# Turning q, k, x1 and three weights in squares of 32 on VectorE instead of in squares of 128 on TensorE

**Trace summary.** The page is one execution under the profiler, slowest core; times in us unless marked ns, Lnnn a source line. Parts: engine busy times, 40 slices in busy tenths (PEclk is TensorE's granted clock), DMA queues, the critical chain, the costliest instruction groups (busy, mean ns, idle before and its releaser), DMA issues.

```text
span 1698.3 us, 35146 instructions
## 1 busy us (share of the span) xinstructions
PE 1667.2 (98%) x12506; PEld 1485.5 (87%) x12506; DVE 844.9 (50%) x1650; ACT 669.3 (39%) x1277; POOL 382.3 (23%) x266
## 2 busy tenths in 40 slices
PE   7999999999999999999999999999999999999999
PEld 6999999988888888887888777788889999999998
DVE  6878788863333333345777767611112332333342
ACT  5676767662433334334554555312122121111110
POOL 0020303032121411233333433311212221111110
PEclk9999999999999999999999999999999999999999
DMA  8896867642232232334443333333436536333241
GB/s 277 268 286 214 244 213 241 224 160 101 99 123 99 102 109 99 111 99 139 126 148 119 111 112 137 111 139 140 156 131 140 143 103 125 97 108 116 89 123 51
DMA packets 176067, 243.46 MB, mean 143 GB/s; under 512 B 86492, under 2 KB 102876, under 8 KB 175460
## 3 DMA queue, kind: packets, MB, share of 16 engines
q1 hardware_dynamic: 175972, 242.15, 45.4%
HBM read 178.90 MB, written 63.20 MB: 143 GB/s over the span
## 4 chain that ended last, share of the span: by engine, by line
PE 94%; DMA 2%; ACT 1%; issue 1%; DVE 1%; SPq 0%; ACTq 0%; DVEq 0%
PE acc L810 56%; PE acc L668 14%; PE wps L810 7%; PE xps L926 2%; PE xps L647 2%; PE xps L795 2%; PE xps L909 2%; PE xps L784 2%; PE xps L740 2%; PE wps L715 2%; PE wps L647 1%; PE wps L657 1%; DMA cT_d<-cT_sb 1%; DMA x_in<-in_x 1%; PE xps L638 1%
## 5 line engine op out<-in xcount | busy, mean ns | idle before, releaser
L810 PE MATMUL acc<-w_hi,act_hi 128*128 128x512 f32 (+1 forms) x1280 | 499.4, 390 | 3.5 <-DVE c_sum L1191 1.4
L810 PE MATMUL acc<-w_lo,act_hi 128*128 128x512 f32 (+1 forms) x1280 | 488.8, 382 | 0.0
L810 PE MATMUL acc<-w_hi,act_lo 128*128 128x512 f32 (+1 forms) x1280 | 488.6, 382 | 0.0
L1445 POOL TENSOR_TENSOR act_lo<-act_raw,act_hi 128x1024 fp32r<-128x1024 f32 x91 | 229.7, 2524 | 775.7 <-ACT act_hi L1011 775.7
L668 PE MATMUL acc<-wc,x_st 128*128 x2048 | 306.6, 296 | 1.7 <-DVE wc L1162 1.1
L810 PEld LDWEIGHTS acc<-w_hi,act_hi 128*128 128x128 f32 x1280 | 241.2, 188 | 51.0 <-issue 6.2
L810 PEld LDWEIGHTS acc<-w_hi,act_lo 128*128 128x128 f32 x1280 | 241.0, 188 | 45.7
L810 PEld LDWEIGHTS acc<-w_lo,act_hi 128*128 128x128 f32 x1280 | 241.6, 189 | 42.1
L668 PEld LDWEIGHTS acc<-wc,x_st 128*128 128x128 f32 x2048 | 267.1, 188 | 7.8 <-issue 3.9
L1279 DVE TENSOR_SCALAR nat<-acc 128x512 f32<-128x512 f32 x64 | 44.3, 692 | 246.5 <-PE acc L810 246.5
L1439 POOL TENSOR_TENSOR c_sum<-c_sum,c_part 128x256 f32<-128x256 f32 x64 | 66.1, 1033 | 305.8 <-DVE c_sum L1191 305.8
(11 more groups left out here) (153 smaller groups left out, 2425.5 us busy)
## 6 DMA issues: line engine op xcount, KB each, us to landing
wc_raw<-in_L_cond_weight SPq DMA_DIRECT2D x128, 256.0 KB, 4.2
x_tr<-xT_d SPq DMA_DIRECT2D x96, 256.0 KB, 3.7
act_raw<-cT_d SPq DMA_DIRECT2D x48, 512.0 KB, 3.9
gl_st<-g_d SPq DMA_DIRECT2D x64, 136.5 KB, 2.7
x_in<-in_x SPq DMA_DIRECT2D x32, 256.0 KB, 4.4
xT_d<-x_tr SPq DMA_DIRECT2D x32, 256.0 KB, 3.7
cT_d<-cT_sb SPq DMA_DIRECT2D x64, 128.0 KB, 3.7
w_raw<-in_L_attn_w_qkv SPq DMA_DIRECT2D x16, 512.0 KB
```

The source lines that it names most:

```text
L810: last = nc.tensor.matmul(dst, a[:, u, k, :], w[:, k, cols], start=(k == 0 and n == 0), stop=(close and k == KC - 1 and n == 2))
L1445: nc.gpsimd.tensor_tensor(act_lo[:, u, :, :], act_raw[:, u, :, :], act_hi[:, u, :, :].bitcast(F32), ALU.subtract).then_inc(act_lo_ready[u], 1)
```

**Starting point.**

| | before |
|---|---|
| median of 3 runs | 1699.8 us (1699.34 to 1700.87) |
| the profiled execution | 1700.1 us, span 1698.3 us |
| TensorE (PE) busy | 1667.2 us, 98% |
| TensorE's weight loads (PEld) busy | 1485.5 us, 87% |
| VectorE (DVE) busy | 844.9 us, 50% |
| ScalarE (ACT) busy | 669.3 us, 39% |
| GpSimd (POOL) busy | 382.3 us, 23% |
| granted clock of TensorE | 0.998 of full speed |
| DMA, mean over the span | 143 GB/s; the fastest of 40 slices ran at 286, the first at 277 |
| DMA packets | 176067, of them 86492 under 512 B |

**Computes.**

```python
def block(x, ...):
    c   = einsum('bsi,boi->bso', x, w_cond[ids_expert])        # a 1024x1024 weight for each sequence
    qkv = clip(c @ w_qkv.T, -8, 8)
    q, k, v = split(qkv, 3)
    q = layernorm(q) * q_w + q_b;  k = layernorm(k) * k_w + k_b
    # 32 heads of 32: causal softmax with a linear bias by distance
    x1  = x + attention(q, k, v) @ w_out.T
    h   = x1 @ w_base.T + b_base + (x1 @ A[id].T) @ Bw[id].T    # low-rank adapter of the sequence
    out = h @ W_ffn.T + b_ffn + routed low-rank part of h        # the rank is picked by a gate
    return x1 + out
```

**Change tried.**

- q, k and x1: VectorE transposes the tile's 1024 columns in squares of 32x32, in SBUF. The result is not yet the turned tile: within each group of 32 partitions the squares lie where they were. It is stored as rows of 1024. The loads of a later phase (four for each tile, one for each 32 partitions) put the squares into their places, in runs of 32 elements (128 bytes).
- For q and k the scale and bias of the layer norm become two products of VectorE over the 1024 columns, with one column of weights for each square; their weights are loaded by 16 loads instead of 4.
- The weights of k, v and the feed-forward (W): the loads (four a block, runs of 128 bytes) place the squares, and VectorE transposes them into the PSUM banks in which TensorE used to leave them. In phases Q and K it does so ahead of the odd tiles' work, in O behind it. The output weight (O), the attention output and the last 68 rows (feed-forward A and gate) stay with TensorE.
- Each weight block is loaded in the step of its own pair of tiles, where it used to be loaded in the step before.

```diff
@@ tensors @@
-    tr_d = {Q: dram("qT_d", True), K: dram("kT_d", True), V: dram("attT_d", True),
-            O: dram("x1T_d", True)}
+    tr_d = {Q: dram("qT_d", False), K: dram("kT_d", False), V: dram("attT_d", True),
+            O: dram("x1T_d", False)}
@@ over_phases @@
                 before(p)
                 main(p, 0, 0, 0)
-                prep(p, 0)
+                if p != O:
+                    prep(p, 0)
                 if p != Q:
                     tail(p - 1, NT - 1, PAIRS - 1, 1)
+                if p == O:
+                    prep(p, 0)
...
                 pair(PAIRS - 2)
-                main(p, NT - 1, PAIRS - 1, 1)
                 if p == O:
                     prep(p, KC)
+                main(p, NT - 1, PAIRS - 1, 1)
@@ SyncE @@
-                    sp.dma_start(ln_cols[:, n, :], (q_w, q_b, k_w, k_b)[n].rearrange("(k p) -> p k", p=P)).then_inc(cols_in, 16)
+                    for a in range(NB):
+                        sp.dma_start(ln_cols[a * SQ:(a + 1) * SQ, n, :],
+                                     (q_w, q_b, k_w, k_b)[n].rearrange("(m j) -> j m", j=SQ)).then_inc(cols_in, 16)
+
+            def load_squares(dst, rows, loaded):
+
+                for b, part in enumerate(rows):
+                    sp.dma_start(dst[b * SQ:(b + 1) * SQ, :].rearrange("i (k a j) -> i k a j", k=KC, a=NB), part).then_inc(loaded, 16)
...
-                if i == STEPS - NT:
-                    load_w(K, 0)
...
-                    sp.dma_start(w_raw[:, :], w_rows[p][bass.ds(b * P, P), :]).then_inc(w_loaded, 16)
+                    squares = w_rows[p][bass.ds(b * P, P), :].rearrange("(a i) (k b j) -> b i k a j", i=SQ, k=KC, j=SQ)
+                    load_squares(w_raw[:, :], [squares[n, :, :, :, :] for n in range(NB)], w_loaded)
...
+                if p == F:
+                    load_squares(act_raw[:, u, :, :].rearrange("p k n -> p (k n)"), turned_tile(tr_d[O], t), act_loaded[u])
+                    return
...
+            def turned_tile(src, t):
+
+                squares = src[bass.ds(t, 1), :, :].rearrange("o (a j) (k b i) -> b j (o k) a i", j=SQ, k=KC, i=SQ)
+                return [squares[n, :, :, :, :] for n in range(NB)]
...
-                    sp.dma_start(aux[:, n, :], src[bass.ds(t, 1), :, :, :].rearrange("a p k n -> p (a k n)")).then_inc(loaded, 16)
+                    load_squares(aux[:, n, :], turned_tile(src, t), loaded)
...
             def prep(p, b):
-                if not (isinstance(b, int) and b >= KC - 1):
-                    load_w(p + 1, b + 1)
-                elif p == O:
-                    if b == KC - 1:
-                        load_w(G, KC)
-                else:
-                    load_w(p + 2, 0)
+                load_w(p + 1, b)
@@ TensorE @@
             def prep(p, b):
-                turn_w(p + 1, b)
+                if p == V or isinstance(b, int) and b == KC:
+                    turn_w(p + 1, b)
...
-                for k in range(KC):
-                    last = nc.tensor.transpose(xps[(a, b)[k // 4]][:, k % 4 * P:(k % 4 + 1) * P], nat[:, u, k * P:(k + 1) * P], ident[:, :])
-                last.then_inc(turned[u], 1)
@@ ScalarE, tail @@
-                if p in (Q, K):
-                    for k in range(KC):
-                        last = nc.scalar.activation(tr_sb[:, u, k, :], xps[2 * u + k // 4][:, k % 4 * P:(k % 4 + 1) * P], ACT.Identity,
-                                                    scale=ln_cols[:, 2 * p, k:k + 1], bias=ln_cols[:, 2 * p + 1, k:k + 1])
@@ VectorE @@
+            def turn_out(p, i, u):
+
+                dve.wait_ge(tr_stored[u], 16 * uses(p, i) + 1)
+                nc.vector.transpose(tr_sb[:, u, :, :].rearrange("p k n -> p (k n)"), nat[:, u, :]).then_inc(turned[u], 1)
+                if p == O:
+                    dve.wait_ge(turned[u], uses(p, i) + 2)
+                    dve.sem_inc(tr_ready[u], 1)
+
+            def turn_w(p, b):
+
+                dve.wait_ge(w_loaded, 16 * loads(p, b))
+                for h in range(2):
+                    dve.wait_ge(w_lo_ready[h], blocks(p, b))
+                    nc.vector.transpose(wps[h][:, :], w_raw[:, h * 512:(h + 1) * 512]).then_inc(w_turned[h], 1)
+
             def main(p, t, i, u):
...
+                if p in (Q, K) and isinstance(t, int) and t == 0:
+                    turn_w(p + 1, 0)
+                if p in (Q, K) and u == 1 and not (isinstance(t, int) and t == NT - 1):
+                    turn_w(p + 1, i + 1)
                 if p in (Q, K):
...
+                    dve.wait_ge(nat_ready[u], uses(p, i) + 1)
+                    turn_out(p, i, u)
+                    squares = tr_sb[:, u, :, :].rearrange("p k (b i) -> p (k b) i", i=SQ)
+                    for n, op in enumerate((ALU.mult, ALU.add)):
+                        dve.wait_ge(turned[u] if n == 0 else ln_scaled, (uses(p, i) + 2) if n == 0 else NT * p + t + 1)
+                        col = ln_cols[:, 2 * p + n, :].unsqueeze(2).to_broadcast([P, KC * NB, SQ])
+                        nc.vector.tensor_tensor(squares, squares, col, op).then_inc(tr_ready[u] if n else ln_scaled, 1)
...
                 if p == O:
...
+                    turn_out(p, i, u)
...
             def prep(p, b):
+                if p == O and not (isinstance(b, int) and b == KC):
+                    turn_w(p + 1, b)
                 split_w(p + 1, b)
```

More of the change, by code:

```diff
@@ L45, in adaln_attention_ffn @@
     HC = KC // 2
+    SQ = 32
+    NB = P // SQ
     PASSES = 2 * QUARTERS
@@ L104, in adaln_attention_ffn @@
         ids_pack = sb("ids_pack", [1, B // PACK], I32)
-        ln_cols = sb("ln_cols", [P, 4, KC])
+        ln_cols = sb("ln_cols", [P, 4, KC * NB])
         eps_col = sb("eps_col", [P, 1])
@@ L211, in adaln_attention_ffn @@
         acc_free = [sem(f"acc_free{c}") for c in range(3)]
-        stats_step, var_ready, std_ready = (sem(n) for n in ("stats_step", "var_ready", "std_ready"))
+        stats_step, var_ready, std_ready, ln_scaled = (sem(n) for n in ("stats_step", "var_ready", "std_ready", "ln_scaled"))
         nat_ready, turned, tr_ready, tr_stored = (sem2(n) for n in ("nat_ready", "turned", "tr_ready", "tr_stored"))
@@ L344, in acts_in @@
             adapters = sum(t % 2 == u and t <= last for t in ADAPTER_TILES)
-            return 16 * (uses(p, i) + 1 + (P // RANK - 1) * adapters)
+            return 16 * (uses(p, i) + 1 + (P // RANK - 1) * adapters + ((NB - 1) * (i + 1) if p == F else 0))
         def blocks(p, b):
@@ L354, in loads @@
         def loads(p, b):
-            if p < O:
-                return KC * (p - 1) + b + 1
-            return KC * (p - 1) + 4 * (b + 1) if p == O else KC * (p + 2) + b + 1
+            return 4 * blocks(p, b) + (1 if isinstance(b, int) and b == KC else 4)
         block = ctx.enter_context(nc.Block())
@@ L370, in load_columns @@
             def load_columns(n):
-                with nc.allow_non_contiguous_dma(reason="layer norm weights by column"):
-                    sp.dma_start(ln_cols[:, n, :], (q_w, q_b, k_w, k_b)[n].rearrange("(k p) -> p k", p=P)).then_inc(cols_in, 16)
+                with nc.allow_non_contiguous_dma(reason="layer norm weights by square"):
+                    for a in range(NB):
[4 more added lines that the diff above has]
+                    sp.dma_start(dst[b * SQ:(b + 1) * SQ, :].rearrange("i (k a j) -> i k a j", k=KC, a=NB), part).then_inc(loaded, 16)
             def load_block(g):
@@ L580, in prep @@
             def prep(p, b):
-                if not (isinstance(b, int) and b >= KC - 1):
-                    load_w(p + 1, b + 1)
-                elif p == O:
-                    if b == KC - 1:
-                        load_w(G, KC)
-                else:
-                    load_w(p + 2, 0)
+                load_w(p + 1, b)
             def tail(p, t, i, u):
                 sp.wait_ge(tr_ready[u], uses(p, i) + 2)
-                sp.dma_start(tr_d[p][bass.ds(t, 1), :, :, :].rearrange("a p k n -> p (a k n)"),
-                               tr_sb[:, 1 if p == V else u, :, :].rearrange("p k n -> p (k n)")).then_inc(tr_stored[u], 16)
+                dst = (tr_d[p][bass.ds(t, 1), :, :, :].rearrange("a p k n -> p (a k n)") if p == V
+                       else tr_d[p][bass.ds(t, 1), :, :].rearrange("a p d -> p (a d)"))
+                sp.dma_start(dst, tr_sb[:, 1 if p == V else u, :, :].rearrange("p k n -> p (k n)")).then_inc(tr_stored[u], 16)
             def tail_last(t, i, u):
@@ L766, in scores_all @@
             def scores_all(t, i, u):
-                pe.wait_ge(q_loaded, 16 * t + 16)
-                pe.wait_ge(k_loaded, 16 * t + 16)
+                pe.wait_ge(q_loaded, 16 * NB * (t + 1))
+                pe.wait_ge(k_loaded, 16 * NB * (t + 1))
                 if isinstance(t, int) and t == 0:
@@ L891, in prep @@
             def prep(p, b):
-                if p == Q and isinstance(b, int) and b == 0:
-                    for w in range(2):
-                        pe.wait_ge(cT_ready[w], QUARTERS * PAIRS + 1)
-                turn_w(p + 1, b)
```

(50 more changed lines are left out.)

**After the run.** Run time went down by 1.2%.

| | before | after |
|---|---|---|
| median | 1700.2 us (1699.3 to 1700.9, 4 runs) | 1682.4 us (1674.3 to 1684.0, 4 runs) |
| ratio to before | | 0.988, 95% interval 0.9855 to 0.9904 |
| the profiled execution | 1700.1 us, span 1698.3 us | 1680.9 us, span 1679.1 us |
| TensorE busy | 1667.2 us, 98%, 12506 matmuls | 1619.1 us, 96%, 11930 matmuls |
| VectorE busy | 844.9 us | 1060.7 us |

What follows compares the result with a forecast made beforehand. The prediction took TensorE, busy for 98% of the span, to bound the kernel: 1699.8 - 62.6 (transposes removed) + 14 (VectorE stalls 3, phase V 8, column loads 3) = 1651 us, 8 times in 10 between 1634 and 1690.

Steps and rivals of the forecast that it cites:

- 14 us in all: Sum of the added costs: 3 us of VectorE stalls, 8 us in phase V, 3 us of first-stage column loads.
- TensorE sheds 72 turns of 0.87 us, 62.6 us.: 48 tiles (q, k, x1) and 24 weight blocks each lose one TensorE turn of eight transposes, 62.6 us, all on the chain.
- VectorE has room for the added work, 9.8 us of 11.2, at a price of about 3 us.: Phase q: VectorE's work per tile, at most 9.8 us, fits beside 11.2 us of products; 3 us allowed for stalls.
- two terms of 1.3 us: Last two terms of VectorE's sum per tile, 3.6 + 3.6 + 1.3 + 1.3 = 9.8 us.
- the price of one product: VectorE's elementwise passes of 1024 columns: about 1.2 us each, if they go like the 1.22 us full-width product.
- w_out comes about 1 us late in each of 8 pairs of phase V (v and the attention), 8 us.: Phase V: loads ahead of w_out's turn overfill the time from the scores' end, stalling about 1 us per pair, 8 us.
- 13.5 against 12.3: Phase V, per pair: activations, q and k, w_out and latency fill 13.5 us; 12.3 us lie between scores' end and w_out's turn.
- The late fetch was priced in phase V alone.: w_out, no longer fetched a pair ahead, adds 3.3 us to phase V's loads, part of its 8 us stall.
- Twelve more loads of norm weights may cost 3 us.: Crowded first stage: twelve more column loads of layer norm weights may cost 3 us.

**Why the forecast had the direction right and the size wrong.**

The main cause, outright: the transposes taken from TensorE were worth what was forecast, and about 41 us of it were given back by two things that the turning can do without. The weight blocks are fetched a pair of tiles too late (28 us), and the layer norm weights are loaded element by element (13 us). The forecast had put 14 us in all against the transposes; the measured price was about 45 us. With the norm weights loaded as rows the kernel took 1669.7 us, and with the weight blocks also fetched a pair ahead, in phase O excepted, it took 1641.6 us, against 1682.4 us for the change as it is and 1700 to 1702 us before.

Point by point:

- *TensorE sheds 72 turns of 0.87 us, 62.6 us.* Right. TensorE has 576 matmuls less, 72 x 8, and the kernel with both repairs (norm weights as rows, weight blocks ahead except in phase O) is 60.5 us ahead of the kernel before in the profiled executions and 60.6 us by the medians.
- *VectorE has room for the added work, 9.8 us of 11.2, at a price of about 3 us.* Right in kind, half the size. The transposes of 1024 columns took 1.25 us, as assumed. The two products with the norm weights took 2.0 us each on average and not 1.2 (127.5 us for 64), so VectorE was done with a tile just as the next one was ready. The sum of 9.8 also has two terms of 1.3 us that were not worked out; in the trace a tile gets one of them, the turn of a weight block or its split. With 4.3 us for the two products a tile comes to 10.4 us, so 9.8 was near partly by luck. With norm weights as rows and every block fetched ahead, leaving the two products out took 6.0 us off. The step that failed is the price of one product, taken from a row in which VectorE began first and GpSimd's subtraction beside it was the one that grew longer; beside the long products of the changed kernel the subtraction had begun first.
- *w_out comes about 1 us late in each of 8 pairs of phase V (v and the attention), 8 us.* Right in mechanism, too small. TensorE waited 13.4 us in 7 waits for the output weight (w_out), 1.9 us each. The forecast's own terms left 1.2 us a pair, 13.5 against 12.3, which it rounded down. It added up the DMA time of q and k (6.7 us) and of w_out (3.3 us) and 1.5 us of latency. On the chain stood SyncE's issue: 7.1 us for the eight loads of q and k, 3.1 us for the four of w_out, and then 3.3 us until the last had landed, 13.3 us from 897.06 to 910.33. So q and k were near, and w_out with its latency was the term too small, 6.4 us against 4.8. Between 1030 and 1035 TensorE was busy for 3.0 of 5 us at a granted clock of 0.60, so a wait also costs some time at the lower clock. With the norm weights as rows, the profiled stretch from V's tile 1 to O's tile 1 went 19.5 us better with the blocks ahead than without (6.9 us gained on the kernel before, against 12.6 lost).
- *The late fetch was priced in phase V alone.* This is the step that failed most. It also opens phases Q and O (the products for q and the output projection) with a wait: VectorE has to turn the first block ahead of the first clip, and the block is issued at 395.5 and lands at 402.3, so TensorE stands for 6.2 us. At the start of O the block landed at 1103.2, and VectorE's turn, the copy and the split of the activations followed one another until TensorE ran at 1108.8. The forecast looked at the steady pairs and not at the first block of a phase. That a phase start alone can pay for it shows in the old kernel with nothing changed but the fetch: 13 us slower, 1715.4 against 1702.2. In its profile, 18.7 us behind, 12 us came at the starts of Q, V and O and none between the pairs of V.
- *Twelve more loads of norm weights may cost 3 us.* The size failed, by four: loaded as rows they give back 12.7 us by the medians (some 9 us of it can be seen in the profiled stretch itself, where the changed kernel fell back 10.5 us and the one with rows 1.4). SyncE spent 16.6 us on sixteen loads of 1024 single elements, with loads of x and expert weights queued behind them in its program. TensorE ran nothing from 180 to 185 us and at half of its clock, 1.2 GHz, from 185 to 190, in a stage that keeps SyncE and the queues busy. The page "DMA: Bandwidth & Descriptors" of the Trainium skill (Rules for kernel authors) says that a last dimension which is not contiguous becomes one descriptor per element; the trace agrees, 15872 packets fewer when the same values came as rows.

What was tried in between and fell: fetching every block a pair ahead, as the old kernel did, was expected to bring 25 us and made the kernel 21 us slower than the change as it is (1703.3 us). It gave back the waits in Q, V and at the start of O. But in phase O VectorE turns the block behind the residual sum; SyncE waited for that turn with the load of the next x behind it, and TensorE waited 33.8 us for the sum. Where a turn moves to another engine and another place, the old place of the fetch need not be right any more.

What stays open: with both repairs the kernel is 2 us above the old time of the same session less the transposes (1702.2 - 62.6 = 1639.6). What VectorE's products cost there is not shown, as no kernel had both repairs and no products. The profiled executions differ more than the medians: from norm weights as rows alone to both repairs 35 us against 28 us, and for the late fetch in the old kernel 18.7 us against 13. The four kernels with the norm weights in rows still enter Q (its first tile) 3.0 to 8.4 us behind the kernel before, and why was not settled; over the stretch of the norm loads they fell back 0.6 to 1.4 us only. Executions of the kernel before themselves range from 1699.1 to 1707.5 us.

**What to carry to other kernels.**

When work is taken from the engine that bounds a kernel, price what the change does to the order of the loads as carefully as the work itself: the first block of each phase, and what stands in front of a load in the issuing engine's program. A load in short runs also holds the engine that issues it (7.1 us for q and k of one tile here, where long runs took less than 1 us), so the time to issue, and the time to land after the last issue, have to be in the sum. And before giving an engine a new job, look at what the others do at that moment: the same product cost 1.2 us or up to 3.1 us, depending on its neighbour and on which of the two began first.

**What the runs showed of the hardware that was not expected.**

VectorE nearly stood still while a subtraction of GpSimd, begun before it, went on. The product with the norm weights took between 1.22 and 3.13 us for the same shape in the changed kernel; min, median and max in ns, from the group of the norm weights' tile:

```profile
L1310 DVE TENSOR_TENSOR tr_sb<-tr_sb,ln_cols x64: 1224/2118/3132, 409.2 to 767.1; 128x1024 f32<-128x1024 f32 x64
```

GpSimd's timeline beside VectorE's shows why one of them is long:

```profile
468.13 2.40 POOL L1471 TENSOR_TENSOR act_lo<-act_raw,act_hi 128x1024 fp32r<-128x1024 f32 x1 [9.66 <-ACT act_hi L1010]
```

```profile
468.59 3.02 DVE L1310 TENSOR_TENSOR tr_sb<-tr_sb,ln_cols 128x1024 f32<-128x1024 f32 x1
```

GpSimd's subtraction ran until 470.53, and VectorE's product, begun at 468.59, ended at 471.61, 1.08 us after it and 3.02 us after its start; the next one, without such a neighbour, took 1.23 us. In other tiles an overlap of 1.28 us made two products 3.62 us instead of 2.45. In all 27 products that ran beside such a subtraction alone, the time less the overlap was 1.08 to 1.09 us. The order decides who waits. The row from which the forecast took its 1.22 us, in the kernel before, had the same neighbour, but VectorE began 0.54 us ahead of it. VectorE kept its time, and GpSimd took 2.94 us in place of 2.40:

```profile
1311.79 1.22 DVE L1315 TENSOR_TENSOR nat<-w_raw,bb_row 128x1024 f32<-128x1024 f32 x1
...
1312.33 2.94 POOL L1445 TENSOR_TENSOR act_lo<-act_raw,act_hi 128x1024 fp32r<-128x1024 f32 x1 [9.06 <-ACT act_hi L1011]
```

The page "SBUF — State Buffer" of the Trainium skill (SBUF: two separate sides) calls the port pair of the two engines an exclusive lock, held for the whole instruction, when VectorE reads two inputs from SBUF beside a GpSimd operation that reads SBUF. There the first to start has it. The trace agrees: product and overlap add up to within 0.15 us (1.22 + 1.94 = 3.16 against 3.02). VectorE's transposes, which have one input, kept their time (1245 to 1248 ns in 48), also in three that ran from start to end beside a subtraction already begun, as the one at 546.32.

The time to issue a load was far from constant: of the loads of norm weights, one of 32 packets took SyncE 0.42 us as a rule, and one of 1024 packets from 0.43 to 3.8 us, mostly about 0.56 us. That the long ones waited for room in the queues is likely, as the 16 engines were busy for 86 to 90% from 180 to 190 us, but it was not shown.
